# Sparse-attention block: score matmuls in one run beside the second counts, and two of the eight first counts of a group on VectorE behind rankings

**Profile.** One profiled execution on the slowest core, in us unless ns is written; L12 is line 12 of the kernel. 1 busy time (PEld: TensorE's weight loads), 2 busy tenths in 40 slices (PEclk: granted clock), 3 DMA queues, 4 the chain that ended last, 5 costly groups with the idle time before them and its releaser, 6 DMA issues. The chain is left out here.

```text
span 6446.0 us, 105175 instructions
## 1 busy us (share of the span) xinstructions
PE 4869.0 (76%) x24652; PEld 2261.9 (35%) x24652; DVE 4913.0 (76%) x8051; ACT 5027.7 (78%) x8882; POOL 3435.0 (53%) x6900
## 2 busy tenths in 40 slices
PE   7876676777777777777777777677777777767888
PEld 4443222333332332323333333233333333325665
DVE  6674877888887888878888888788788788755665
ACT  3434988999998998989999999899999899852333
POOL 2222655666665655656666666566666566542221
PEclk9888888988888888888888889888888898878899
DMA  4342111111111111111111111111111111113332
GB/s 147 141 164 97 49 42 46 48 49 50 51 50 41 49 51 41 50 43 49 50 49 51 50 48 48 47 48 48 48 51 50 42 51 50 41 38 110 113 115 76
DMA packets 398148, 400.03 MB, mean 62 GB/s; under 512 B 206320, under 2 KB 273904, under 8 KB 397296
## 3 DMA queue, kind: packets, MB, share of 16 engines
q1 hardware_dynamic: 397296, 391.50, 19.4%
HBM read 288.36 MB, written 102.24 MB: 61 GB/s over the span
## 5 line engine op out<-in xcount | busy, mean ns | idle before, releaser
L946 ACT ACTIVATE sign_out<-Z,tneg 128x1024 bf16<-128x1024 f32 x3072 | 3510.0, 1144 | 189.4 <-DVE Z L1117 163.5
L1117 DVE TENSOR_SCALAR_CACHE_REDUCE Z<-ps_s,shift_in 128x1024 f32<-128x1024 f32 x1024 | 1299.4, 1280 | 602.7 <-PE ps_s L1235 559.5
L806 POOL TENSOR_SCALAR Y<-Z,y_scale,y_bias 128x1024 f32<-128x1024 f32 x1024 | 1398.7, 1373 | 221.7 <-issue 180.1
L969 ACT ACTIVATE PR<-ps_d 128x512 f32<-128x512 f32 x2048 | 1211.7, 592 | 357.5 <-PE ps_m L1268 202.3
L1252 PE MATMUL ps_d<-qa,ka 128*128 128x512 bf16 x2048 | 873.5, 427 | 759.3 <-DVE M L1107 624.1
L1268 PE MATMUL ps_m<-PR,v_in 128*64 128x512 f32 x4096 | 1160.7, 646 | 347.5 <-ACT PR L969 347.5
L1128 DVE MAX8 cand<-Y 128x8 f32<-128x1024 f32 x1024 | 1234.5, 1215 | 0.0
L1233 PE MATMUL ps_s<-ka,qa 128*128 128x512 bf16 x2048 | 885.3, 432 | 204.8 <-DVE Z L1117 158.6
L1123 DVE TENSOR_SCALAR Y<-Y 128x1024 int32<-128x1024 int32 x1024 | 776.6, 758 | 191.1 <-POOL Y L806 191.1
L1257 PEld LDWEIGHTS ps_d<-identb,M 128*128 128x128 bf16 x8192 | 705.3, 107 | 599.8 <-issue 203.7
L1257 PE MATMUL ps_d<-identb,M 128*128 128x128 bf16 x8192 | 881.5, 236 | 0.0
(11 more groups left out here) (173 smaller groups left out, 5377.3 us busy)
## 6 DMA issues: line engine op xcount, KB each, us to landing
qa<-q_parts SPq DMA_DIRECT2D x512, 128.0 KB
ka<-k_parts SPq DMA_DIRECT2D x256, 128.0 KB
ka<-k_parts SPq DMA_DIRECT2D x512, 64.0 KB
qb<-q_parts SPq DMA_DIRECT2D x256, 128.0 KB
kb<-k_parts SPq DMA_DIRECT2D x512, 64.0 KB
q_parts<-p_qp SPq DMA_DIRECT2D x16, 1536.0 KB, 5.2
k_parts<-p_kp SPq DMA_DIRECT2D x16, 1536.0 KB, 5.2
att<-oT SPq DMA_DIRECT2D x256, 66.0 KB
```

The lines of the kernel that those rows point to most:

```text
L806: nc.gpsimd.tensor_scalar(Y[t % YRING][:, :], zo[:, t, :], y_scale[:, t:t + 1], y_bias[:, t:t + 1], ALU.mult, ALU.add).then_inc(y_ready, 1)
L946: nc.scalar.activation(sign_out[t % 2][:, :], source[:, t, :], ACT.Sign, bias=at[:, t:t + 1], scale=BELOW, accum_out=acc[r][:, t:t + 1]).t ...
L969: nc.scalar.activation(PR[j % PRING][:, :], ps_d[j % DB][:, :], ACT.Exp, scale=SCALE).then_inc(exp_done, 1)
L1117: nc.vector.tensor_scalar(zn[:, t, :], ps_s[t % 2][:, :], shift_in[old][:, t:t + 1], None, ALU.add, ALU.max, accum_out=top[:, t:t + 1]).th ...
```

**Timings so far.**

| quantity | before |
|---|---|
| median of 3 runs | 6445.7 us |
| profiled execution, own time | 6447.76 us |
| profiled execution, span | 6446.0 us |
| ScalarE busy, whole span | 5027.7 us (78%) |
| VectorE busy, whole span | 4913.0 us (76%) |
| TensorE busy, whole span | 4869.0 us (76%) |
| GpSimd busy, whole span | 3435.0 us (53%) |
| mean granted TensorE clock | 0.874 of full speed |

**Task.**

```python
# x: 16 batches x 1024 tokens x 256 features, 8 heads of 32
scores = jnp.einsum('bhnd,bhmd->bhnm', q, k) / jnp.sqrt(jnp.float32(hd))
topk_vals = jax.lax.top_k(scores, 512)[0]
threshold = topk_vals[..., -1:]
scores = jnp.where(scores < threshold, jnp.float32(-1000000000.0), scores)
attn = jax.nn.softmax(scores, axis=-1)
out = jnp.einsum('bhnm,bhmd->bhnd', attn, v)
# x + out @ Wo + bo, then a gated feed-forward layer with its own residual
```

**Change tried.** TensorE now computes the scores tiles 2 to 7 in one run, ahead of all but the first three of `distance`. The transposed scores go half by half (j goes over the eight row tiles of one half of the columns, then of the other), each product follows its own exponent, and the ring of exponents has eight buffers in place of four. ScalarE makes the first counts of tiles 0 to 5 only; VectorE makes those of tiles 6 and 7, each behind a ranking, and GpSimd converts their result. The exponents move to later places: two beside the second counts, six beside the first, eight beside the third. The copy of a finished product moves into the next iteration.

```diff
-        PRING = 4
+        PRING = 8
...
-        CNT = 3 * T
+        FA = 6
+        CNT = 2 * T + FA
...
# GpSimd
                     pool.wait_ge(counted, after_first(k))
+                    pool.wait_ge(counted_dve, (T - FA) * (k + 2))
                     pool.sem_inc(passed_pool, 1)
+
+                    nc.gpsimd.tensor_scalar(acc[0][:, FA:T], above[:, FA:T], 2.0, -float(N), ALU.mult, ALU.add)
+                    pool.drain()
...
# ScalarE
                 def copy_product():
-                    act.wait_ge(pv_done, PAIRS * (g + 1))
...
+                    act.wait_ge(pv_done, BLK * g)
...
                 for t in range(T):
                     if do_b:
                         second(t)
-                    if do_d and t >= 4:
-                        exponent(t - 4)
-                for t in range(T):
+                    if do_e and t == 1:
+                        copy_product()
+                    if do_d and t >= FA:
+                        exponent(t - FA)
+                for t in range(FA):
                     if do_a:
                         first(t)
-                    if do_d and t >= 1 and t < 7:
-                        exponent(t + 3)
+                    if do_d:
+                        exponent(T - FA + t)
                 for t in range(T):
                     if do_b:
                         third(t)
-                    if do_d and t < 6:
-                        exponent(t + 10)
-                    if do_d and t == 6:
-                        copy_product()
+                    if do_d:
+                        exponent(T + t)
...
# VectorE
-                    dve.drain().then_inc(exact, 1)
+                    dve.sem_inc(exact, 1)
...
+                def first(t):
+                    if t == FA:
+                        dve.wait_ge(p0_ready, k + 2)
+
+                        if steady or k >= 0:
+                            dve.wait_ge(p1_ready, k + 1)
+                    dve.wait_ge(evac_done, T * (k + 1) + t + 1)
+
+                    wait(dve, counted_dve, (T - FA) * (k + 1) + t - FA)
+                    nc.vector.tensor_scalar(marks[:, :], zn[:, t, :], guess[:, t:t + 1], None, ALU.is_gt,
+                                            ALU.add, accum_out=above[:, t:t + 1]).then_inc(counted_dve, 1)
...
-                if do_c:
-                    for t in range(2, T):
+                for t in range(2, T):
+                    if do_c:
                         if t + 1 < T:
                             turn_y(t + 1)
                         rank(t)
+                    if do_a and FA <= t + 4 < T:
+                        first(t + 4)
...
# TensorE
-                    t, nh = j // NB, j % NB
+                    t, nh = j % T, j // T
...
-                    if j < NB:
+                    if t == 0:
                         pe.wait_ge(m_ready, T * g + T // NB * (nh + 1))
...
-                def products(t):
-
-                    pe.wait_ge(exp_done, BLK * g + NB * (t + 1))
-                    if t == 0 and (steady or k > 2):
+                def product(j):
+
+                    t, nh = j % T, j // T
+                    pe.wait_ge(exp_done, BLK * g + j + 1)
+                    if j == 0 and (steady or k > 2):
                         pe.wait_ge(copied, g)
-                    for h in range(NB):
-                        last = nc.tensor.matmul(ps_m[h * COLS:(h + 1) * COLS, :], v_in[par][:, t, :],
-                                                PR[(NB * t + h) % PRING][:, :], start=(t == 0), stop=(t == T - 1))
-                    last.then_inc(pv_done, 1)
+                    nc.tensor.matmul(ps_m[nh * COLS:(nh + 1) * COLS, :], v_in[par][:, t, :], PR[j % PRING][:, :],
+                                     start=(t == 0), stop=(t == T - 1)).then_inc(pv_done, 1)
...
-                for j in range(DB, BLK + DB):
-                    if do_a and j - DB < T - 2:
-                        scores(2 + j - DB)
-                    if do_d:
+                if do_a:
+                    for t in range(2, T):
+                        scores(t)
+                if do_d:
+                    for j in range(DB, BLK + DB):
                         if j < BLK:
                             distance(j)
-                        if j >= DB + 1 and (j - DB) % NB == 1:
-                            products((j - DB) // NB)
+                        product(j - DB)
```

More of the change, by code:

```diff
@@ L601, in attend @@
         acc = [sb(f"acc{r}", [P, T]) for r in range(3)]
+        above, guess = sb("above", [P, T]), sb("guess", [P, T])
+        marks = sb("marks", [P, N], BF16)
         move, square, far = sb("move", [P, T]), sb("square", [P, T]), sb("far", [P, T])
@@ L651, in attend @@
         counted = sem("counted")
+        counted_dve = sem("counted_dve")
         p0_ready = sem("p0_ready")
@@ L677, in attend @@
         BLK = NB * T
-        PAIRS = T
-        CNT = 3 * T
+        FA = 6
+        CNT = 2 * T + FA
         UNROLL = 30
@@ L711, in after_second @@
         def after_second(k):
-            return CNT * k + 2 * T
+            return CNT * k + FA + T
         def after_first(k):
-            return T if isinstance(k, int) and k < 0 else CNT * k + 3 * T
+            return FA if isinstance(k, int) and k < 0 else CNT * k + 2 * FA + T
         def after_third(k):
-            return CNT * k + (3 if isinstance(k, int) and k == GROUPS - 1 else 4) * T
+            return CNT * k + (FA if isinstance(k, int) and k == GROUPS - 1 else 2 * FA) + 2 * T
         @block.sync
@@ L754, in iteration @@
                     if steady or k - 3 >= 0:
-                        sp.wait_ge(pv_done, PAIRS * (k - 2))
+                        sp.wait_ge(pv_done, BLK * (k - 2))
                     load_d(k - 1, 1 - par)
@@ L825, in iteration @@
                     nc.gpsimd.tensor_scalar(tneg[old][:, :], shift_in[old][:, :], -1.0, None, ALU.mult)
+                    nc.gpsimd.tensor_scalar(guess[:, :], shift_in[old][:, :], 1.0, None, ALU.mult)
                     nc.gpsimd.tensor_scalar(hstep[old][:, :], shift_in[old][:, :], 0.5 * SPACING, None, ALU.mult)
@@ L952, in first @@
                     act.wait_ge(evac_done, T * (k + 1) + t + 1)
-                    sign(0, t, zn, tneg[old], after_first(k) - T + t)
+                    sign(0, t, zn, tneg[old], after_first(k) - FA + t)
                 def second(t):
@@ L967, in exponent @@
                     if steady or k > 2 or j >= PRING:
-                        act.wait_ge(pv_done, PAIRS * g + (j - PRING) // 2 + 1)
+                        act.wait_ge(pv_done, BLK * g + j - PRING + 1)
                     nc.scalar.activation(PR[j % PRING][:, :], ps_d[j % DB][:, :], ACT.Exp,
@@ L972, in copy_product @@
                 def copy_product():
-                    act.wait_ge(pv_done, PAIRS * (g + 1))
-                    if steady or k >= 4:
-                        act.wait_ge(at_stored[par], turn(k, par, -4, 16 * NB) + 16 * NB)
-                    nc.scalar.copy(oT[par][:, :], ps_m[:, :]).then_inc(copied, 1)
+                    act.wait_ge(pv_done, BLK * g)
+                    if steady or k >= 5:
+                        act.wait_ge(at_stored[old], turn(k, par, -5, 16 * NB) + 16 * NB)
+                    nc.scalar.copy(oT[old][:, :], ps_m[:, :]).then_inc(copied, 1)
                 for t in range(T):
```

**Predicted.** ScalarE was taken to bound the kernel before, VectorE to be busier after: 39.8 + 2.7 less about 2.8 and 1.1 gives 38.6 us a group. Over 128 groups 1.2 us save about 155 us: 6290 us, within 6130 to 6430.

**After the run.** Run time stayed within half a per cent, up by 0.31%.

The change made the kernel slower by 0.3%: 6467.2 us median of 13 runs (6457.85 to 6473.85) against 6448.2 us of the kernel before in the same session (13 runs), a ratio of 1.0031 with a 95% interval of 1.0022 to 1.0039. The profiled execution took 6463.9 us, its span 6462.1 us.

A forecast was written before the change was run, and what follows sets the result against it.

The forecast's parts named there:

- ScalarE sets the pace: Attention stage: ScalarE, busy 0.897 or 35.7 us of a 39.8 us group, was taken to bound the kernel before.
- VectorE's counts cost what an evacuation costs: The two counts moved to VectorE were priced like evacuations of the same shape, 1.280 and 0.083 us.
- Half or more of VectorE's 4.5 us wait for scores goes: Scores in one run were to remove about 2.8 us a group of VectorE's wait; the third tile's part stays.
- The wait for GpSimd shrinks by 1.1 us a group: VectorE's 1.4 us wait for GpSimd was to give 1.1 us off VectorE's path in each group.
- the sum's main step: VectorE's path per group: 39.8 + 2.7 for counts, less about 2.8 and 1.1 of waits, or 38.6 us.
- The way to the other side: VectorE keeps its whole 4.5 us wait, counts add 2.7 us a group, 6790 us; slower by over 0.2% had 0.14.
- the forecast gain: Attention stage: 1.2 us a group over 128 groups, about 155 us; faster by over 0.2% had 0.81.

**Why the prediction was wrong.**

The prediction said 6290 us and faster; measured were 6467 us, 0.3% slower. The main cause is a ring through GpSimd and VectorE that paces the kernel before and after alike and that the change leaves as long as it was. It goes from the end of VectorE's second evacuation along GpSimd's serial chain of small operations and Y tiles, the scaled tiles of scores that VectorE ranks (22 us to the seventh tile in both kernels), over VectorE's last rankings, GpSimd's threshold and VectorE's drops (the marking of scores under the threshold), back to the second evacuation. In an ordinary group this takes 38.8 us before and 38.9 us after, on average. An extra 1.83 us in GpSimd's chain cost 1.6 us a group in the changed kernel and 1.2 us in the kernel before; taking small operations out of the way of the Y tiles, without removing any work, gave the kernel before 2.2%, and 2.7% (170 of 6416 us) to the changed kernel with its products issued two by two again, as they were before.

- "ScalarE sets the pace" was the first step that failed. It was read from a busy share of 0.897. With all counts back on ScalarE the changed kernel took 6475 us against 6467 us, and the intervals of the two ratios overlap; the kernel before ran 2.2% faster with ScalarE's work unchanged and its share at 0.920. The Trainium skill, in "Perfetto Trace Analysis", section "Identifying the Most-Contended Engine", names the engine with the highest occupancy as the one to optimise first. This case's runs do not agree with that rule: two counts a group less on ScalarE, the busiest engine with all counts on it (0.896), brought nothing that was measured, and a reorder on the least busy of the four, GpSimd at 0.61, brought 2.2%.
- "VectorE's counts cost what an evacuation costs" held: 1.255 us each and 0.08 us for the read of the sum, where 1.280 and 0.083 us were taken. VectorE's whole work came to 33.9 us a group, where 34.9 us were taken.
- "Half or more of VectorE's 4.5 us wait for scores goes" held: 1.6 us stayed. It was a wait beside the ring and not in it: VectorE met the time again at its next wait, for the Y tiles.
- "The wait for GpSimd shrinks by 1.1 us a group" is the term of the sum that was wrong. The prediction first says that this wait shrinks little, and then takes 1.1 of its 1.4 us off the path; it grew from 1.4 to 2.6 us. With it failed the sum's main step, that a group is VectorE's path of 39.8 us with counts added and waits taken off. VectorE's waits were added and subtracted as if each stood alone; but the wait for the Y tiles is what remains after everything that VectorE does beside GpSimd's 22 us, and 2.9 us less waiting ahead of it, with 2.7 us of counts in the same stretch, moved the slack and not the end. With those counts taken back from VectorE, its wait for Y tiles rose to 5.1 us and the time did not fall.
- The products were not priced at all. Ordered one by one they kept TensorE busy 7.5 us longer a group. With the products in pairs again the changed kernel took 6416 us, so this order cost 0.8%, and it explains why the kernel came out slower than before and not a little faster: without it the change gains 0.5% (ratio 0.9952). The way in which it costs time, a loop through TensorE (scores, thirteen of the transposed tiles, then the drops that wait for the last of them) that is at times longer than the ring, is read from the drops' waits (21.7 us in 4000 us with single products, none with pairs) and was not tested by itself.
- The way to the other side, a wait for scores that stays whole, did not happen.

Part of the forecast gain is there once the ring is shorter. With the small GpSimd operations out of the way, the kernel before took 6313 us and the changed kernel with its products two by two 6245 us: 1.1% between them, for the two counts, the run of scores, the new places of the exponents and of the copy, and the larger ring of exponent buffers together. What each of them brings was not tested.

**What to carry to other kernels.**

In a pipeline of engines that wait for each other, trace one ring from an event to the same event of the next iteration, and ask whether the change touches any part of it; a busy share of 0.9 doesn't prove that an engine sets the pace, and an engine at 0.6 may. A wait that is removed is worth nothing while a later wait of the same engine in the same iteration ends on something that did not move. Before betting on a ring, lengthen it by one harmless operation, and when shortening it, see that the new order delays no other chain: one reorder here brought 0.2%, and its waits show that it put off the third counts by the making of one tile.

**What the runs showed of the hardware.**

Two products with 64 output rows each, written to different halves of the partitions of one PSUM tile and issued back to back, run beside each other. In the kernel before four passes of f32, two products, are listed with 1.08 us together, and the next matmul starts 1.01 us after their start:

```profile
3018.20 1.08 PE L1268 MATMUL ps_m<-PR,v_in 128*64 128x512 f32 x4
```

In the changed kernel two passes, one product, are listed with 1.07 us, and the next matmul starts 1.00 us after their start; the granted clock was 1.00 around both rows:

```profile
3019.21 1.07 PE L1293 MATMUL ps_m<-PR,v_in 128*64 128x512 f32 x2
```

The Trainium skill, in "TensorEngine Tiling (Array Packing)", section "Key Properties", says that tiles of the array work independently and can run matmuls in parallel. These rows agree with that.

The mean granted TensorE clock rose from 0.874 to 0.954, with TensorE busy 0.883 of the stage in place of 0.759, without any gain in time.

VectorE's 128x1024 int32 operation on a Y tile slowed from a mean of 713 ns in the changed kernel to 859 ns in the fastest one, with products two by two and the small GpSimd operations behind the Y tiles. In the trace of the fastest one it took 678 ns on average where no Y tile was in the making on GpSimd (483 operations) and 1048 ns where one was (455), 1678 ns at most. No run changed this overlap by itself.
